# A fused retention and bit-quantized FFN kernel: the down product, its finish and its store run two steps behind their tile instead of one

## The diff under test

The down product, its finish on VectorE and its store move from step s + 1 of tile s to step s + 2; the transpose of the hidden values stays in step s + 1. There is one step more at the end, the loop begins at step 4 instead of 3, and so LOOPS, which is (64 - 3 - 2 - FIRST) // 8, goes from 7 to 6: the eight steps of one turn, and one step more at either end, are written out.

```diff
--- before.py
+++ after.py
@@ -66,7 +66,7 @@
         return self.of((CH - 1) * BODY // CH, (CH - 1) * (self.k // CH) + b)
 
 
-FIRST = 3
+FIRST = 4
 LOOPS = (NT - LAG - 2 - FIRST) // BODY
 
 
@@ -76,7 +76,7 @@
     eng.wait_ge(sem, value)
 
 
-def steps(eng, one, end=NT + 1):
+def steps(eng, one, end=NT + 2):
 
     for s in range(-LAG - 1, FIRST):
         one(Tile(None, s))
@@ -276,9 +276,9 @@
                 sp.dma_start_transpose(hqT[:, t.k % 2, :, :], hq[:, :]).then_inc(hqT_landed, 16)
 
             def step(s):
-                n, t = s + LAG, s - 1
-                if t.exists():
-                    transpose_h(t)
+                n, t = s + LAG, s - 2
+                if (s - 1).exists():
+                    transpose_h(s - 1)
                 if n.exists() and (n + 4).exists():
                     load_ctx(n + 4)
                 if (n - 1).exists():
@@ -311,7 +311,7 @@
             load_x(first[3])
             load_weight(DOWN, range(WPARTS))
             load_ctx_and_tables(first[3])
-            for s in range(-LAG - 1, NT + 1):
+            for s in range(-LAG - 1, NT + 2):
                 step(Tile(None, s))
             for slot in range(2):
                 sp.wait_ge(out_stored[slot], 16 * NT // 2)
@@ -772,8 +772,8 @@
                     scale_h(s)
                 if n.exists():
                     residual(n)
-                if (s - 1).exists():
-                    finish(s - 1)
+                if (s - 2).exists():
+                    finish(s - 2)
                 if n.exists():
                     ln2_stats(n)
                     ln2_wait(n)
@@ -820,8 +820,8 @@
 
                 wait(pe, attn_copied, n.times(1, 0))
                 wait(pe, x2_done, n.times(1, 0))
-                if (n - LAG - 2).exists():
-                    wait(pe, y_done, n.times(1, -LAG - 1))
+                if (n - LAG - 3).exists():
+                    wait(pe, y_done, n.times(1, -LAG - 2))
                 for g in range(GR):
                     for j in range(HPG):
                         cols, r = slice(P * g, P * (g + 1)), slice(HD * j, HD * (j + 1))
@@ -885,8 +885,8 @@
                 if t.i is None and t.k == 0:
                     pe.wait_ge(w_ready, WPARTS * 3)
 
-                if (t + 1 + LAG).exists():
-                    wait(pe, attn_copied, t.times(1, LAG + 2))
+                if (t + 2 + LAG).exists():
+                    wait(pe, attn_copied, t.times(1, LAG + 3))
                 wait(pe, y_done, t.times(1, 0))
                 for k in range(KB):
                     last = mm(dn_ps, hqT[:, t.k % 2, k, :], wd[:, k, :], start=(k == 0), stop=(k == KB - 1))
@@ -934,8 +934,8 @@
                     up(s, 1)
                 if n.exists():
                     transpose_attn(n)
-                if (s - 1).exists():
-                    down(s - 1)
+                if (s - 2).exists():
+                    down(s - 2)
                 if (n + 1).exists():
                     transpose_qk(n + 1)
 
```

## The computation

```python
x = x + retention(layernorm(x), ctx, ctx)      # xpos rotation, decay mask, no softmax
h = layernorm(x)
gate, up = silu(bitlinear(h, w_gate)), bitlinear(h, w_up)
x = x + bitlinear(gate * up, w_down)

def bitlinear(x, w):                           # both quantized
    return einsum('bsi,oi->bso', act_quant(x), weight_quant(w))
```

## The kernel as it stood

| | before |
|---|---|
| time, median of 3 | 1060.17 us (1059.94 to 1061.84) |
| the profiled execution: its time | 1059.56 us |
| the profiled execution: its span | 1057.7 us |
| TensorE matmuls (PE) | 982.5 us, 93% |
| TensorE weight loads (PEld) | 558.0 us, 53% |
| VectorE (DVE) | 823.9 us, 78% |
| ScalarE (ACT) | 687.5 us, 65% |
| GpSimd (POOL) | 624.0 us, 59% |
| mean granted TensorE clock | 0.974 |

### One profiled run, no edit

The page is one execution under the profiler, slowest core; times in us unless marked ns, Lnnn a source line. Parts: engine busy times, 40 slices in busy tenths (PEclk is TensorE's granted clock), DMA queues, the critical chain, the costliest instruction groups (busy, mean ns, idle before and its releaser), DMA issues.

```text
span 1057.7 us, 27901 instructions
## 1 busy us (share of the span) xinstructions
PE 982.5 (93%) x11014; PEld 558.0 (53%) x11014; DVE 823.9 (78%) x1440; ACT 687.5 (65%) x670; POOL 624.0 (59%) x903
## 2 busy tenths in 40 slices
PE   2457999999999999999999999999999999999995
PEld 2334555555555555555555555555555555555531
DVE  4888878787887778787888878887887878787752
ACT  4785666765676667666666666676667656766562
POOL 4766556665765566566665756676566656756200
PEclk9758999999999999999999999999999999999997
DMA  9922434443444444344434443444344434442332
GB/s 362 380 64 54 93 99 92 101 106 86 98 96 100 103 89 99 94 107 89 101 91 92 110 93 95 91 105 103 90 92 98 109 93 91 102 101 55 62 75 59
DMA packets 201310, 111.59 MB, mean 105 GB/s; under 512 B 171344, under 2 KB 171344, under 8 KB 200144
## 3 DMA queue, kind: packets, MB, share of 16 engines
q1 hardware_dynamic: 201168, 109.61, 41.4%
HBM read 50.86 MB, written 16.78 MB: 64 GB/s over the span
## 4 chain that ended last, share of the span: by engine, by line
PE 83%; DVE 8%; issue 5%; ACT 3%; DMA 1%; SPq 0%; DVEq 0%; ACTq 0%
PE gu_ps L878 21%; PE at_ps L892 19%; PE gu_ps L869 18%; PE at_ps L828 6%; PE at_ps L853 6%; PE at_ps L859 4%; PE at_ps L815 3%; PE at_ps L804 2%; PE at_ps L808 2%; DVE sm L569 2%; PE at_ps L841 1%; DMA ffn<-in_w_gate_t 1%; DVE wgu L685 1%; ACT ffn L469 1%; ACT ffn L449 1%
## 5 line engine op out<-in xcount | busy, mean ns | idle before, releaser
L449 ACT ACTIVATE ffn<-ffn,hqs 128x2048 f32<-128x2048 f32 x64 | 128.3, 2004 | 206.9 <-DVE hqs L644 206.9
L869 PE MATMUL gu_ps<-wgu,xqT 128*128 128x512 bf16 x1024 | 244.1, 382 | 10.7 <-ACT ffn L444 6.2
L878 PE MATMUL gu_ps<-wgu,xqT 128*128 128x512 bf16 x1024 | 244.7, 382 | 0.0
L892 PE MATMUL at_ps<-stage_up 128*128 128x512 bf16 x1024 | 233.9, 382 | 8.3 <-DMA stage_up<-ffn 8.3
L346 POOL TENSOR_TENSOR ve<-mv,eps 128x1 f32<-128x1 f32 x64 | 15.4, 241 | 323.3 <-DVE mv L596 323.3
L618 DVE TENSOR_TENSOR ffn<-gu_ps,ffn 128x1024 f32<-128x1024 f32 x128 | 156.1, 1219 | 60.3 <-PE gu_ps L878 49.8
L569 DVE TENSOR_TENSOR sm<-at_ps,causal_sb 128x1024 f32<-128x1024 f32 x128 | 150.9, 1217 | 65.9 <-PE at_ps L828 62.9
L444 ACT ACTIVATE ffn<-gu_ps,sgu 128x1024 f32<-128x1024 f32 x128 | 142.0, 1109 | 58.1 <-PE gu_ps L869 54.8
L869 PEld LDWEIGHTS gu_ps<-wgu,xqT 128*128 128x128 bf16 x1024 | 99.8, 98 | 121.8 <-ACT ffn L444 19.5
L892 PEld LDWEIGHTS at_ps<-stage_up 128*128 128x128 bf16 x1024 | 100.7, 98 | 117.7 <-DMA stage_up<-ffn 9.4
L624 DVE TENSOR_REDUCE pmax<-ffn 128x1 f32<-128x1024 f32 x128 | 154.9, 1210 | 2.3
(11 more groups left out here) (78 smaller groups left out, 1287.3 us busy)
## 6 DMA issues: line engine op xcount, KB each, us to landing
x_sb<-in_x SPq DMA_DIRECT2D x64, 256.0 KB, 2.6
c_sb<-in_ctx SPq DMA_DIRECT2D x64, 256.0 KB, 2.6
out<-ffn SPq DMA_DIRECT2D x64, 256.0 KB, 2.5
tab<-in_tables SPq DMA_DIRECT2D x8, 512.0 KB, 11.6
ffn<-in_w_gate_t SPq DMA_DIRECT2D x4, 1024.0 KB, 11.9
stage_up<-in_w_up_t SPq DMA_DIRECT2D x4, 1024.0 KB, 17.7
ffn<-in_w_down_t SPq DMA_DIRECT2D x4, 1024.0 KB, 7.0
xqT<-xq SPq DMA_TRANSPOSE x64, 2.4
```

The lines of the kernel that those rows point to most:

```text
L449: a.activation(pr[:, t.k % 2, :], pr[:, t.k % 2, :], ACT.Copy, scale=hqs[:, t.k % 2:t.k % 2 + 1], bias=MAGIC).then_inc(h_rounded, 1)
L869: last = mm(gu_ps[:, 0, 512 * c:512 * (c + 1)], xqT[:, t.k % 4, k, :], wg[:, k, 1024 * half + 512 * c:1024 * half + 512 * (c + 1)], start= ...
L878: last = mm(gu_ps[:, 1, 512 * c:512 * (c + 1)], xqT[:, t.k % 4, k, :], wu[:, k, 1024 * half + 512 * c:1024 * half + 512 * (c + 1)], start= ...
L892: last = mm(dn_ps, hqT[:, t.k % 2, k, :], wd[:, k, :], start=(k == 0), stop=(k == KB - 1))
```

## Measured

About level: a run takes 0.25% less time than it did.

The kernel with the change took 1057.77 us (median of 13 runs, 1054.50 to 1060.64), beside 1059.94 us for the kernel before (13 runs, 1058.72 to 1061.84): a ratio of 0.9975, with a 95% interval of 0.9963 to 0.9986. Timed again in a later series, beside the experiments, it took 1058.25 us beside 1059.22 us: 0.9995 (0.9985 to 1.0006). So the change gives something between a quarter of a per cent and nothing that can be measured.

A forecast was written before the change was run, and what follows sets the result against it. It took the chain from the up product over VectorE and ScalarE to the q/k copy as the bound, not the down product. Terms +1.5 - 0.1 - 0.5 + 0.3 - 0.6 = +0.6 us gave 1060.8 us, range 1058.6 to 1063.0.

The forecast's parts named there:

- the shadow of another chain: Steady step: the 3.62 us down product hides behind the chain from up product over VectorE and ScalarE to the q/k copy.
- Step 1 gets a gap and a slowed up product: Step 1, losing its down product: step 0's gap, then an up product of 3.45 us instead of 1.90; +1.5 us.
- The shorter distance: Step 1, on the chain: the shorter distance gives 0.1 us back.
- -0.5 us from the clock: Tail: two down products behind the last up product may keep part of the clock, about -0.5 us.
- +0.3 from the store beside the last transpose: Tail: the store of tile 62 runs beside the last transpose, about +0.3 us, a guess.
- One turn of the loop fewer: Loop: one turn fewer saves 0.6 us of idle before the gate products that is not ScalarE's.
- The named way to slower: Step 2 and end: second clock-slowed product, last transpose delayed over 1 us, no clock gain; some 1063.5 us; slower 0.20.

## Review

### Why the prediction was wrong

The forecast was 1060.8 us, no change, with a range of 1058.6 to 1063.0; 1057.77 us lies below it. The main cause of the measured gain is that VectorE no longer fetches its loop body anew at each turn, because the change's rewriting of the first steps shifted its code; the one turn fewer adds to it. With nothing but 27 small instructions put ahead of VectorE's program, and the down product left one step behind, the kernel before ran at 0.9973 (0.9961 to 0.9985) of its time; VectorE's idle time at a turn fell from 3.35 to 0.24 us, and the packets on the queue that brings its code from 42 to 13. The traces before and after differ by 5.7 us more than the forecast has it: of these 3.7 lie at the loop's turns, 1.3 in the first steps and 0.6 at the end.

- *The down product lies in the shadow of another chain, so its delay brings nothing in the steady steps.* Right. The up product's end and the next scores are 6.42 us apart in both kernels, and steps away from the loop's turns take 15.30, 15.30, 15.00 and 14.29 us in both.
- *Step 1 gets a gap and a slowed up product: +1.5 us.* The gap came, 3.31 us ahead of the scores of step 2, and the up product behind it took 3.50 us instead of 1.90; from these scores to those of step 3 it was 16.98 us instead of 15.50. The first three steps together are nevertheless level, because the step before (to the scores of step 1) was 1.30 us shorter in this execution. Which of the first steps the lower clock hits differs between executions: that earlier step took from 17.61 to 19.47 us in the eight traces, with the change and without. And of five traces with the change four show the 16.98 us; in the fifth, with the same gap, it was 15.30, and the earlier step took 19.18. So this term was right in kind, and that it does not show in the sum is chance.
- *The shorter distance gives back 0.1 us.* From the scores of step 1 to those of step 2 it was 15.77 us instead of 15.98, so 0.2.
- *At the end, -0.5 us from the clock and +0.3 from the store beside the last transpose.* The last down product took 5.19 us instead of 6.04; in the second trace of the same kernel it took 6.18. The transpose was not delayed: from its issue to the down product it was 4.36 us before and 4.39 after. Together the end gave 0.8 us in one trace and took 0.2 in the other.
- *One turn of the loop fewer gives 0.6 us.* This is the step that failed. The term was sized from TensorE's idle time before the gate products alone, 4.5 us over seven turns (it falls at the six jumps back from a turn's end to the loop's head, 0.75 us at each). A jump back cost more than that, on another engine and a step later: 0.92 us in the step of the jump and 0.80 us in the step behind it, the latter from VectorE's 3.3 us. Six such jumps cost 10.3 us before; five cost 6.0 us after. From step 3 to step 60 the trace shows 4.34 us less, and 2.96 in a second trace, where 0.6 was forecast. And the term took a turn's price for fixed. It is set by where the loop bodies lie in the code, which the change moved for every engine. What pointed to it stood in the waits of the trace before, not in the rows that the term was taken from: VectorE's line 533 with 19.7 us of idle time, at six places, that nothing explained.

The named way to slower, a second slowed product in step 2 and a delayed last transpose, did not come.

What the shift gives is partly taken back on TensorE, where it brings a second stall of about 0.5 us after a jump. With the loop begun at step 4 alone and the down product left in place, that stall was 0.7 to 1.0 us and the kernel stood at 1.0005 (0.9995 to 1.0015) of before. With the change and 34 more TensorE instructions at the start, it was 0.9 to 1.3 us and the kernel stood at 1.0020 (1.0008 to 1.0032). These two have their loop bodies in like places and differ in the down product's distance. So the moved down product itself brings no gain; whether it costs up to 0.15% can't be told, since the intervals overlap and the two ran on different chips.

Two things stay open. The size of the gain: 0.9975 in one series and 0.9995, with an interval that holds 1, in another; and the two profiled executions of the change are the fastest of 13 and the second fastest of 12, so that their traces show more than the medians. And VectorE's price with the change: with the loop begun at step 11 and 28 small writes ahead of VectorE's program instead of 13, VectorE was idle for 3.2 to 3.5 us at each turn again and the loop's stretch grew by 5.6 us in the trace, but the medians, 0.9984 and 0.9986 of before, did not differ. The gain from VectorE's place is thus shown on the kernel before; that it makes up the same share of the change's own gain rests on the traces.

### What to carry to other kernels

Before a change to a loop's first steps is priced, look at every engine's idle time at the loop's turns that nothing explains, and at the packets of the instruction queues: code that is fetched anew at each turn shows there. A small gain or loss of a change that rewrites code around a loop is not yet the change's: put filler instructions ahead of the old loop until it lies where the new one does, and compare with that. Work that lies in the shadow of another chain can be moved by a step without gain, and its absence can leave a gap behind which TensorE runs at the lower clock (here 3.31 us, and in four of five traces the next up product took some 3.5 us instead of 1.90).
